# VectorE's order of masks and low parts in a masked graph layer

**Profiler page.** How to read it: one execution, slowest core, us unless ns; L and a number is a source line. 1 busy time by engine, 2 the same in 40 slices (tenths; PEclk the granted TensorE clock), 3 DMA queues, 4 the chain that set the end, 5 groups by cost and what they waited for, 6 DMA issues and landing times.

```text
span 463.0 us, 7234 instructions
## 1 busy us (share of the span) xinstructions
PE 449.6 (97%) x2156; PEld 377.7 (82%) x2156; DVE 291.0 (63%) x635; ACT 237.2 (51%) x450; POOL 255.1 (55%) x221
## 2 busy tenths in 40 slices
PE   8998999999999999999999999999999999999983
PEld 7877888888888888888888888888888888888762
DVE  3456656676666666657657565667666666665664
ACT  4555346464554655555464554645455465554451
POOL 2384646735666555755647464673566655563442
PEclk9999999999999999999999999999999999999997
DMA  7901002303032021311213120220303203020211
GB/s 276 407 21 45 31 17 92 103 35 136 0 138 93 30 106 45 136 45 59 77 45 136 45 105 31 91 99 37 136 0 136 91 19 119 1 91 1 78 59 46
DMA packets 10819, 37.72 MB, mean 81 GB/s; under 512 B 1200, under 2 KB 1712, under 8 KB 10800
## 3 DMA queue, kind: packets, MB, share of 16 engines
q1 hardware_dynamic: 10800, 37.49, 21.9%
HBM read 29.10 MB, written 8.39 MB: 81 GB/s over the span
## 4 chain that ended last, share of the span: by engine, by line
PE 86%; DVE 5%; ACT 4%; issue 2%; POOL 1%; POOLq 0%; DVEq 0%
PE ring L294 43%; PE zt L294 34%; PE fin L294 9%; DVE ring L720 2%; ACT rel_hi L477 2%; ACT sq L534 1%; DVE rel_lo L703 1%; POOL sqsum L647 1%; DVE xo L776 1%; DVE zt_lo L703 1%; DVE stats L781 0%; POOL rstd L639 0%; ACT zt_hi L477 0%; DVE wv_hl L703 0%; ACT sqsum L534 0%
## 5 line engine op out<-in xcount | busy, mean ns | idle before, releaser
L647 POOL TENSOR_TENSOR sqsum<-sqsum,sq 128x512 f32<-128x512 f32 x112 | 145.0, 1295 | 152.7 <-ACT sq L534 152.7
L477 ACT ACTIVATE rel_hi<-ring 128x512 fp32r<-128x512 f32 x128 | 76.6, 599 | 205.6 <-DVE ring L720 205.6
L703 DVE TENSOR_TENSOR rel_lo<-ring,rel_hi 128x512 fp32r<-128x512 f32 x128 | 88.6, 692 | 121.2 <-ACT sq L534 115.7
L294 PE MATMUL zt<-rel_hi,xn_hi 128*128 128x512 f32 x256 | 101.4, 396 | 3.8 <-DVE zt_lo L703 2.3
L294 PE MATMUL ring<-y_hi,xt_hi 128*128 128x512 f32 x256 | 100.0, 391 | 0.0
L294 PE MATMUL ring<-y_lo,xt_hi 128*128 128x512 f32 x256 | 100.0, 390 | 0.0
L294 PE MATMUL zt<-rel_hi,xn_lo 128*128 128x512 f32 x256 | 99.8, 390 | 0.0
L294 PE MATMUL zt<-rel_lo,xn_hi 128*128 128x512 f32 x256 | 99.8, 390 | 0.0
L294 PE MATMUL ring<-y_hi,xt_lo 128*128 128x512 f32 x256 | 99.6, 389 | 0.0
L720 DVE TENSOR_TENSOR ring<-ring,adj_sb 128x512 f32<-128x512 f32 x128 | 88.1, 688 | 10.2 <-PE ring L294 9.7
L534 ACT ACTIVATE sq<-ring 128x512 f32<-128x512 f32 x112 | 66.6, 594 | 0.0
(11 more groups left out here) (61 smaller groups left out, 482.7 us busy)
## 6 DMA issues: line engine op xcount, KB each, us to landing
raw<-xT SPq DMA_DIRECT2D x16, 512.0 KB, 3.3
xo<-x SPq DMA_DIRECT2D x16, 512.0 KB, 3.2
out<-xo SPq DMA_DIRECT2D x15, 512.0 KB, 2.7
raw<-x SPq DMA_DIRECT2D x14, 512.0 KB, 3.2
adj_sb<-adj SPq DMA_DIRECT2D x8, 512.0 KB, 10.3
wqk_sb<-wqk SPq DMA_DIRECT2D x1, 512.0 KB, 3.5
out<-xo SPq DMA_DIRECT2D x4, 128.0 KB, 2.3
wv_raw<-wvT SPq DMA_DIRECT2D x1, 256.0 KB, 10.0
```

The costliest lines, as they stand in the source:

```text
L294: return nc.tensor.matmul(o, l, r, start=start, stop=stop)
L477: return nc.scalar.activation(dst, src, ACT.Copy)
L647: nc.gpsimd.tensor_tensor(sqsum[h][:, :], sqsum[h][:, :], sq[(ADDS * h + j - 1) % 2][:, :], ALU.add).then_inc(added, 1)
L703: return nc.vector.tensor_tensor(dst, src, hi.bitcast(F32), ALU.subtract)
```

**Timings so far.**

| | before |
|---|---|
| time, median of 3 runs | 464.82 us (463.78 to 465.66) |
| the profiled execution's own time | 464.72 us |
| span of its trace | 463.0 us |
| TensorE (PE) busy | 449.6 us (97%) |
| VectorE (DVE) busy | 291.0 us (63%) |
| ScalarE (ACT) busy | 237.2 us (51%) |
| GpSimd (POOL) busy | 255.1 us (55%) |
| chain that ended last, PE's share | 86% |
| DVE low parts: idle before them, behind ACT's square | 115.7 us |
| ACT high parts: idle before them, behind DVE's mask | 205.6 us |

**Reference program.**

```python
B, N, D = 8, 1024, 256
q, k, v = x @ Wq.T, x @ Wk.T, x @ Wv.T
rel = einsum('bnd,bmd->bnm', q, k)
rel = adjacency.T[None, :, :] * rel
rel = rel / norm(rel, axis=2, keepdims=True)
x = layernorm(x + einsum('bnm,bmd->bnd', rel, v), axis=-1)
```

**Patch.** In every unit VectorE's queue is put in another order. The mask of tile j+1 stands ahead of the low part of tile j; before, mask and low part of one tile stood together. The small operations between them keep their places but for a few. No operation and no semaphore wait is added or removed.

```diff
                 mask(u, k, 0)
                 if has_p:
                     column_sums(p, kp)
+                mask(u, k, 1)
                 rel_split(u, k, 0)
                 if has_p:
                     column_hi(p)
-                mask(u, k, 1)
-                if has_p:
                     column_lo(p)
-                rel_split(u, k, 1)
-                if has_p:
                     zt_split(p, 0)
                 mask(u, k, 2)
+                rel_split(u, k, 1)
                 if has_p:
                     zt_split(p, 1)
+                mask(u, k, 3)
                 rel_split(u, k, 2)
                 if has_w:
                     y_split(w, kw, 0)
-                mask(u, k, 3)
                 if has_p:
                     wait_norm(p)
                 if has_q:
                     shift_of(u - 2, k)
                 if has_p:
                     keep_own(p)
+                mask(u, k, 4)
                 rel_split(u, k, 3)
                 if has_p:
                     norm_squares(p)
...
                     add_x(p, kp, 0)
                     add_x(p, kp, 1)
-                mask(u, k, 4)
+                mask(u, k, 5)
                 if has_p:
                     tile_stats(p, kp, 0)
                 rel_split(u, k, 4)
...
                     add_x(p, kp, 3)
                     tile_aggr(p, kp, 1)
-                mask(u, k, 5)
+                mask(u, k, 6)
                 if has_p:
                     tile_stats(p, kp, 2)
                 rel_split(u, k, 5)
+                if has_w:
+                    y_split(w, kw, 1)
                 if has_p:
                     wait_stats(p, 2)
                     tile_stats(p, kp, 3)
                     tile_aggr(p, kp, 2)
                     wait_stats(p, 3)
-                if has_w:
-                    y_split(w, kw, 1)
+                mask(u, k, 7)
                 if has_p:
                     tile_aggr(p, kp, 3)
-                mask(u, k, 6)
-                if has_p:
                     variance(p, kp, 0, NT)
                 rel_split(u, k, 6)
-                mask(u, k, 7)
                 if at(u, LAST):
                     shift_of(u - 1, kp)
                 rel_split(u, k, 7)
```

More of the change, by code:

```diff
@@ L822, in unit @@
                     column_hi(p)
-                mask(u, k, 1)
-                if has_p:
                     column_lo(p)
+                    zt_split(p, 0)
+                mask(u, k, 2)
                 rel_split(u, k, 1)
                 if has_p:
-                    zt_split(p, 0)
-                mask(u, k, 2)
-                if has_p:
                     zt_split(p, 1)
+                mask(u, k, 3)
                 rel_split(u, k, 2)
```

**Predicted.** The prediction took TensorE to bound the kernel, with VectorE's order mattering only where TensorE waits for it. 464.8 - 1.75 (first two units) - 0.6 (end) = 462.4 us, range 461.4 to 464.4.

**After the run.** Run time stayed within half a per cent, down by 0.49%.

The changed kernel takes 462.33 us (median of 7 runs, 461.54 to 462.80); the one before took 464.49 us in the same 7-run comparison. The ratio is 0.9951, with a 95% interval of 0.9938 to 0.9963: a gain of 2.16 us, small but clear of the measurement's scatter. One of the 25 (1165.24 us), and one of ten with the new order in the second unit alone (645.11 us), fell far outside the rest, and the ratios leave them out.

What follows compares the result with a forecast made beforehand.

Steps and rivals of the forecast that it cites:

- The front: First two units: VectorE keeps up with the look-ahead, so TensorE's waits of 0.21 and 1.34 us go; some 1.75 us.
- the restart: TensorE's start after each of its two waits in the first two units, booked at about 0.1 us each.
- the 1.2 us booked: First units: VectorE's time per tile with the look-ahead, about 0.6 + 0.6 us, against 2.52 us before.
- The middle: Middle units: low parts, scores' banks and later row norms have room, so nothing is given back there.
- the tail: End of the kernel: low part 6's wait grows about 0.4 us, low part 7's 0.87 us nearly vanishes; 0.6 us booked.
- The prediction's list of waits: TensorE's waits: 0.21 and 1.34 us in the first two units, 0.40 and 0.87 us at the end.
- faster by over 0.5%: Whole kernel: outcome of 462.5 us or less, chance 0.50.
- within 0.5%: Whole kernel: outcome less than 0.5% from the time before, either way, chance 0.43.
- The rival that the prediction named: 13 middle units: low part or bank 0.3 us late in each, 466.3 us; chance of over 0.5% slower 0.07.

Runs made afterwards that it cites:

- the 25: Launches of the unchanged kernel before, timed again beside the follow-up experiments; median 464.25 us, with the 1165.24 us launch left out of the ratios.

**Why the prediction was right, and which step of it missed.**

**The main cause is the lag of the first unit.** The kernel became 2.16 us faster (464.49 to 462.33 us), in the main because in the first unit VectorE no longer falls behind TensorE. At the start four tiles of scores come 1.36 us apart, while the old order took 2.52 us for one: mask, then 1.22 us of standing behind ScalarE's high part and square, then the low part. With the next mask in that hole a tile took 1.44 us. The lag had cost TensorE 0.51 us in the first unit and 1.50 us in the second. Timed beside a kernel before of 464.25 us, the kernel with the new order in the first unit alone took 462.36 us and both costs were gone; with it in the second unit alone 463.11 us; with it everywhere but in these two units 463.91 us.

**The front: right, a little small.** The prediction read TensorE's two waits there, 0.21 and 1.34 us, added 0.1 us each for the restart and booked 1.75 us. The distances between TensorE's matmuls of the norms, one in each unit, give 2.01 us. The mis-sized part is the first wait: the idle time in a row is counted from the modelled end of the matmul in front, 0.39 us after its start, though in a full stream the next one starts 0.227 us after it (six take 1.36 us). So a stop between two such matmuls costs about 0.16 us more than its row shows: at 32.42 us the row says 0.21, and with 0.16 us and the restart's 0.1 (the second matmul after the stop follows 0.34 us behind the first in place of 0.227) that is an estimate of 0.47, near the 0.51 us by which the stretch shrank. The same sum fits the last unit: there one wait of TensorE read 0.73 us, and when it was taken away (told below) the stretch became 0.99 us shorter, which is 0.73 + 0.16 + 0.1. The wait of 1.34 us cost 1.50 us; it stands behind a short matmul, where the 0.16 us isn't due.

The prediction also had the old order put VectorE behind in both first units. The lag is built in the first alone: with only that unit changed, the second took 27.53 us in the old order. And a tile took 1.44 us in place of the 1.2 us booked, which cost nothing: scores come 1.36 us apart, and VectorE was now waiting for them at its masks.

**The middle: right.** The prediction said that nothing is lost or won there, since every low part has room before TensorE wants it. TensorE's period was 27.53 us per unit before and after. With the new order everywhere but in the first two units, the kernel was only 0.34 us faster than the one before, and the middle still had 27.53 us per unit.

**The step that failed: the tail.** The tail is the end of the last unit, from TensorE's last matmul of the norms but one to its last. The prediction booked 0.6 us there: the wait for low part 6 should grow by 0.4 us, that for low part 7 nearly vanish. Measured, the tail gave nothing: it took 19.17 us before and 19.18 us after. The wait for low part 6 grew from 0.40 to 0.55 us, and that for low part 7 only shrank from 0.87 to 0.73 us. Mask 7 did come earlier, and so did ScalarE's square; but with it GpSimd's last addition came earlier too, and it now ran just when VectorE reached its small shift operation. That operation was held for 1.25 us in place of 0.16, and low part 7 stands behind it in the queue. With GpSimd made to wait for the shift, the shift took 0.16 us, the wait for low part 7 vanished, the tail took 18.19 us and the kernel 461.42 us. Low part 6 was held up in the same way, by less: `var_eps`, which stands ahead of it, took 0.42 us in place of 0.16 and ended with the GpSimd addition that ran beside it. No run took that away. The prediction followed VectorE and ScalarE, and never asked what GpSimd would be doing at the new time. The trace of before had the sign of it: in six middle units the shift took 0.81 us, each time beside a GpSimd operation, and about 0.15 us in all others. It cost nothing there.

**A gain that was not read.** In the last unit TensorE also waited 1.00 us for the low part of `zt` before (0.71 us after), worth 0.28 us. The prediction's list of waits left it out. It and the larger front (0.28 and 0.26 us) made up for most of the tail (0.6 us): 2.35 us forecast, 2.16 us measured. The kernel before also took 464.49 us in the comparison, where the prediction had started from 464.8. So the total of 462.4 us is closer than its parts were, and the agreement to a tenth is partly luck. The gain of 0.49% lies on the border between "faster by over 0.5%" and "within 0.5%", to which the prediction gave 0.50 and 0.43, so it doesn't tell the two apart.

**The rival that the prediction named** (a low part, or the bank it frees, 0.3 us late in each middle unit, 466.3 us) did not happen. It needed a mask without scores to hold back something urgent. VectorE does stand at masks now, 118.7 us in all, but what stands behind them has room.

**What to carry to other kernels.**

Where two engines work in turns on a tile, put the next tile's first step between the two steps of this one in the in-order queue. It pays only where the bounding engine still waits: here at the front and a little in the last unit, not in the twelve middle ones measured. Look for a lag that starts in one stage and is paid in the next, and check it by changing one stage alone. When an operation moves in time, list what every other engine does at its new time, GpSimd included, and look in the trace of before for a small operation whose longest duration is far above its median.

**What the runs showed of the hardware.**

A short VectorE operation whose operands all lie in SBUF can be held until GpSimd's running operation ends, and the profile books this as busy time, not as a wait. The changed kernel's `var_eps` (a row of the view of that tile: duration in ns, min/median/max) reads:

```profile
L791 DVE TENSOR_SCALAR var_eps<-meanvar x17: 168/1014/1018, 59.7 to 456.2; 128x4 f32<-128x4 f32 x15, 128x2 f32<-128x2 f32 x2
```

and before the change:

```profile
L791 DVE TENSOR_SCALAR var_eps<-meanvar x17: 157/161/207, 59.4 to 458.2; 128x4 f32<-128x4 f32 x15, 128x2 f32<-128x2 f32 x2
```

The same operation takes 1.01 us in place of 0.16 in the median, because it now falls into a GpSimd operation: in all 14 units where it is long, it ends 0.02 to 0.03 us after one. The three of about 0.17 us meet none. A middle unit of the changed kernel, VectorE:

```profile
246.24 0.42 DVE L781 BATCH_NORM_STATS2 stats<-xo 128x6 f32<-128x256 f32 x1
...
252.32 1.02 DVE L791 TENSOR_SCALAR var_eps<-meanvar 128x4 f32<-128x4 f32 x1
```

and GpSimd:

```profile
245.48 1.30 POOL L647 TENSOR_TENSOR sqsum<-sqsum,sq 128x512 f32<-128x512 f32 x1
...
252.02 1.30 POOL L654 TENSOR_TENSOR xt_lo<-raw,xt_hi 128x512 fp32r<-128x512 f32 x1
```

`var_eps` ends at 253.34, GpSimd's operation at 253.32. The statistics at 246.24, which read one SBUF operand, run through GpSimd's addition at their usual 0.42 us, and so do masks and low parts (0.7 us), which read one operand from PSUM. Before the change it was the shift that was held, in six middle units; here VectorE and GpSimd:

```profile
102.10 0.81 DVE L797 SCALAR_TENSOR_TENSOR shift<-meanvar,rstd 128x4 f32<-128x4 f32 x1
...
101.61 1.29 POOL L654 TENSOR_TENSOR xt_lo<-raw,xt_hi 128x512 fp32r<-128x512 f32 x1
```

The durations of `var_eps` and the shift together grew from 9.4 to 17.5 us over the kernel, and VectorE's busy time from 291.0 to 297.9 us, though it does the same work. In the middle the hold is free; in the last unit it took back the tail's gain.

The Trainium skill, page "SBUF — State Buffer", section "SBUF: two separate sides", describes a port pair that VectorE and GpSimd share as an exclusive lock, taken for the whole instruction: VectorE operations contend for it in a mode that uses both ports, or with two SBUF inputs against a GpSimd operation that reads SBUF; whoever starts first holds it. By that rule the shift, with two SBUF inputs and started at 444.15, must be held by the addition started at 444.09: the trace agrees, 1.25 us against 0.16 us with GpSimd's addition moved away. Which mode `var_eps` ran in, no run here shows.
